# A graph layer with a mixture of experts: 256 fixed nodes through all six experts on TensorE, and two expert tiles fewer

### Which function is being tuned?

```python
def _L0_ffn_ref(features, router_w1, router_b1, router_w2, router_b2, expert_w1, expert_b1, ...):   # features = layernorm(x)
    rh = relu(features @ router_w1 + router_b1)
    expert_logits = softmax(rh @ router_w2 + router_b2)
    top_w, top_i = top_k(expert_logits, 2)                       # 2 of 6 experts
    routing_weights = softmax(top_w)
    h1 = relu(einsum('bsd,edh->bseh', features, expert_w1) + expert_b1)     # 256 -> 256
    h2 = relu(einsum('bseh,ehf->bsef', h1, expert_w2) + expert_b2)          # 256 -> 256
    expert_out = einsum('bsef,efo->bseo', h2, expert_w3) + expert_b3        # 256 -> 256
    sel = take_along_axis(expert_out, top_i[:, :, :, None], axis=2)
    return sum(sel * routing_weights[..., None], axis=2)
x = x + _L0_ffn_ref(layernorm(x)[None], ...)[0]
```

### What was edited?

The 256 nodes of columns 22 and 23 get no slots: their hits are set to zero and their positions to -1. Instead TensorE computes all six experts for them, straight from `x2T` and the weights: four experts among the products of routing, between the last logits and the turning of the tables, and two at the start of `run_experts`, around the first transpose. ScalarE takes the ReLUs and copies the rows of results out of PSUM, mixed with its 50 copies of `hi1`. VectorE adds bias and weighted rows to x during tiles 4 to 9. `SLOTC` goes from 54 to 50, so 22 tiles of two columns and 6 of one remain. The gates are computed ahead of the wait for `owner_done`. The last sum leaves out the two columns.

```diff
+ALLJ = range(22, 24)
+ALLN = len(ALLJ) * P
+ALLORDER = (("up", 0), ("up", 1), ("mid", 0), ("up", 2), ("rows", 0), ("mid", 1), ("up", 3), ("rows", 1), ("mid", 2),
+            ("rows", 2), ("mid", 3), ("rows", 3), ("up", 4), ("up", 5), ("mid", 4), ("mid", 5), ("rows", 4), ("rows", 5))
+ALLCOUNT = {at: n + 1 for n, at in enumerate(ALLORDER)}
+AHEAD = 4
-SLOTC = (2 * N + NEXP * (P - 1)) // P
+SLOTC = (2 * (N - ALLN) + NEXP * (P - 1)) // P
...
+class AllExperts:
+    def layer(self, e, n, ps):
+        for o in range(DC):
+            for c in range(DC):
+                lo = (n * DC + c) * D + o * P
+                src = self.routed["x2T"][:, 1, c, W - ALLN:W] if n == 0 else self.h[0][:, e % 2, c, :]
+                last = self.nc.tensor.matmul(ps[:, o * ALLN:(o + 1) * ALLN], self.wts["ew12"][:, e, lo:lo + P], src,
+                                             start=(c == 0), stop=(c == DC - 1))
+        return last
+    def relu(self, e, n, ps):
+        bias = self.wts[("eb1", "eb2")[n]]
+        for o in range(DC):
+            last = self.nc.scalar.activation(self.h[n][:, e % 2, o, :], ps[:, o * ALLN:(o + 1) * ALLN], ACT.Relu, bias=bias[:, e, o:o + 1])
+        return last
+    def rows(self, e, ps):
+        for j in range(len(ALLJ)):
+            for c in range(DC):
+                last = self.nc.tensor.matmul(ps[:, j * D:(j + 1) * D], self.h[1][:, e % 2, c, j * P:(j + 1) * P], self.wts["ew3"][:, e, c, :],
+                                             start=(c == 0), stop=(c == DC - 1))
+        return last
+    def keep(self, e, ps):
+        return self.nc.scalar.copy(self.routed["every"][:, e, :, :].rearrange("p j d -> p (j d)"), ps[:, 0:len(ALLJ) * D])
...
 # route_nodes
+    psUp, psMid, psRows = psX, psR, psY[1][1]
...
 # ScalarE
+        def up_relu(e):
+            act.wait_ge(all_product, max(ALLCOUNT["up", e], ALLCOUNT["mid", e - 2] if e >= 2 else 0))
+            nodes.relu(e, 0, psUp[e % 2]).then_inc(all_taken, 1)
...
+        def second_hot(lo, hi):
+            act.wait_ge(hi_ready, 1)
+            for i in range(lo, hi):
+                nc.scalar.activation(hi1[:, 1, i, :], hi1[:, 0, i, :], ACT.Copy, scale=float(i + 1)).then_inc(hiA_ready, 1)
         act.wait_ge(arg_ready, 1)
         nc.scalar.activation(le[:], lg[:], ACT.Exp).then_inc(exp_ready, 1)
+        up_relu(0)
+        up_relu(1)
+        mid_relu(0)
         act.wait_ge(arg_ready, 2)
         nc.scalar.activation(ew[:], dw[:], ACT.Exp).then_inc(exp_ready, 1)
-        act.wait_ge(hi_ready, 1)
-        for i in range(2 * NT):
-            nc.scalar.activation(hi1[:, 1, i, :], hi1[:, 0, i, :], ACT.Copy, scale=float(i + 1)).then_inc(hiA_ready, 1)
+        up_relu(2)
+        keep_rows(0)
+        mid_relu(1)
+        up_relu(3)
+        keep_rows(1)
+        mid_relu(2)
+        keep_rows(2)
+        second_hot(0, 12)
+        mid_relu(3)
+        second_hot(12, 24)
+        keep_rows(3)
+        second_hot(24, 2 * NT)
...
 # TensorE
         logits(*chunks[-1])
+        pe.wait_ge(r_relu, CHUNKS)
+        up(0)
+        up(1)
+        mid(0)
+        up(2)
         pe.wait_ge(consts, 3)
         pe.wait_ge(hits_ready, 1)
         flat = hits[:].rearrange("p e j -> p (e j)")
         nc.tensor.matmul(psRank[:, 0:NEXP * NT], before[:], flat, start=True, stop=True)
         nc.tensor.matmul(psTot[:, 0:NEXP * NT], ones[:], flat, start=True, stop=True).then_inc(ranked, 1)
+        rows(0)
+        mid(1)
+        up(3)
+        rows(1)
+        mid(2)
+        rows(2)
+        mid(3)
+        rows(3)
         pe.wait_ge(hiP_ready, 1)
...
 # VectorE
-        nc.vector.tensor_scalar(hits[:, :, NT - 1], hits[:, :, NT - 1], valid[:, 0:1], None, ALU.mult).then_inc(hits_ready, 1)
+        c.mark(nc.vector.memset(hits[:, :, ALLJ.start:ALLJ.stop], 0.0))
+        c.mark(nc.vector.tensor_scalar(hits[:, :, NT - 1], hits[:, :, NT - 1], valid[:, 0:1], None, ALU.mult))
+        c.join()
+        apart(dve, hits_ready)
...
+        c.mark(nc.vector.memset(pos[:].rearrange("p (k j) -> p k j", k=2)[:, :, ALLJ.start:ALLJ.stop], -1.0))
...
+        dve.wait_ge(exp_ready, 2)
+        c.link(nc.vector.tensor_scalar(dw[:], ew[:], 1.0, None, ALU.add))
+        c.link(nc.vector.reciprocal(gate[:, 0, :], dw[:]))
+        c.link(nc.vector.tensor_tensor(gate[:, 1, :], ew[:], gate[:, 0, :], ALU.mult))
+        every = slice(ALLJ.start, ALLJ.stop)
+        c.link(nc.vector.tensor_tensor(share2[:], hit[:, :, :, every], bcast(gate[:, :, every].unsqueeze(2), [P, 2, NEXP, len(ALLJ)]), ALU.mult))
+        c.mark(nc.vector.tensor_tensor(routed["share"][:], share2[:, 0], share2[:, 1], ALU.add))
         dve.wait_ge(owner_done, 1)
...
-        dve.wait_ge(exp_ready, 2)
-        c.link(nc.vector.tensor_scalar(dw[:], ew[:], 1.0, None, ALU.add))
-        c.link(nc.vector.reciprocal(gate[:, 0, :], dw[:]))
-        nc.vector.tensor_tensor(gate[:, 1, :], ew[:], gate[:, 0, :], ALU.mult)
...
 # run_experts, ScalarE
+        for e in ahead:
+            act.wait_ge(all_product, ALLCOUNT["up", e])
+            nodes.relu(e, 0, psA[e % 2]).then_inc(all_taken, 1)
+        for e in ahead:
+            act.wait_ge(all_product, ALLCOUNT["mid", e])
+            nodes.relu(e, 1, psB[e % 2]).then_inc(all_taken, 1)
+        act.wait_ge(all_product, ALLCOUNT["rows", AHEAD])
+        nodes.keep(AHEAD, psE[AHEAD % 2]).then_inc(all_taken, 1)
         keep_T(0)
+        act.wait_ge(all_product, ALLCOUNT["rows", AHEAD + 1])
+        nodes.keep(AHEAD + 1, psE[(AHEAD + 1) % 2]).then_inc(all_taken, 1)
...
 # run_experts, VectorE
+        def add_all(e):
+            if e == 0:
+                dve.wait_ge(all_taken, len(ALLORDER))
+            c.link(nc.vector.tensor_tensor(every[:, e, :, :], every[:, e, :, :], bcast(eb3[:, e:e + 1, :], [P, len(ALLJ), D]), ALU.add))
+            for n, j in enumerate(ALLJ):
+                c.mark(nc.vector.scalar_tensor_tensor(xN[:, j, :], every[:, e, n, :], share[:, e, n:n + 1], xN[:, j, :], ALU.mult, ALU.add))
...
             if i >= 1:
                 rows_out(i - 1, e[i - 1])
+            if 4 <= i < 4 + NEXP:
+                add_all(i - 4)
...
 # run_experts, TensorE
+        for e in ahead:
+            nodes.layer(e, 0, psA[e % 2]).then_inc(all_product, 1)
+        for e in ahead:
+            pe.wait_ge(all_taken, ALLCOUNT["up", e])
+            nodes.layer(e, 1, psB[e % 2]).then_inc(all_product, 1)
+        pe.wait_ge(all_taken, ALLCOUNT["mid", AHEAD])
+        nodes.rows(AHEAD, psE[AHEAD % 2]).then_inc(all_product, 1)
         transpose(0)
+        pe.wait_ge(all_taken, ALLCOUNT["mid", AHEAD + 1])
+        nodes.rows(AHEAD + 1, psE[(AHEAD + 1) % 2]).then_inc(all_product, 1)
```

More of the change, by code:

```diff
@@ L1338, in columns_up_to, with __init__ @@
     return sum(len(slot_columns(j)) for j in range(i % ring, i + 1, ring))
+class AllExperts:
+    def __init__(self, nc, wts, routed, h1, h2):
+        self.nc, self.wts, self.routed, self.h = nc, wts, routed, (h1, h2)
+    def layer(self, e, n, ps):
[19 more added lines that the diff above has]
+        return self.nc.scalar.copy(self.routed["every"][:, e, :, :].rearrange("p j d -> p (j d)"), ps[:, 0:len(ALLJ) * D])
 def route_nodes(nc, a, io, keep, wts, routed):
@@ L1353, in route_nodes @@
     x2 = a.sb("x2", [P, 2, MC, D])
-    x2T = a.sb("x2T", [P, 2, DC, W])
+    x2T = routed["x2T"]
+    h1 = a.sb("all_h1", [P, 2, DC, ALLN])
+    h2 = a.sb("all_h2", [P, 2, DC, ALLN])
     rh = a.sb("rh", [P, 2, W])
@@ L1417, in route_nodes @@
     ones = a.sb("ones", [P, P], BF16)
+    share2 = a.sb("share2", [P, 2, NEXP, len(ALLJ)])
     psY = [[a.ps(f"psY{k}{i}", [P, 512]) for i in range(2)] for k in range(2)]
@@ L1423, in route_nodes @@
     psRank, psTot, psOwner = psY[0][0], psY[0][1], psY[1][0]
+    psUp, psMid, psRows = psX, psR, psY[1][1]
+    nodes = AllExperts(nc, wts, routed, h1, h2)
     chain = a.sem("chain")
@@ L1451, in route_nodes @@
     owner_done = a.sem("owner_done")
+    all_product, all_taken = routed["all_product"], routed["all_taken"]
     block = a.ctx.enter_context(nc.Block())
@@ L1539, in _, with mid_relu, keep_rows @@
             router_relu(m, k, tiles)
+        def up_relu(e):
+            act.wait_ge(all_product, max(ALLCOUNT["up", e], ALLCOUNT["mid", e - 2] if e >= 2 else 0))
+            nodes.relu(e, 0, psUp[e % 2]).then_inc(all_taken, 1)
+        def mid_relu(e):
+            act.wait_ge(all_product, max(ALLCOUNT["mid", e], ALLCOUNT["rows", e - 2] if e >= 2 else 0))
+            nodes.relu(e, 1, psMid).then_inc(all_taken, 1)
+        def keep_rows(e):
+            act.wait_ge(all_product, ALLCOUNT["rows", e])
+            nodes.keep(e, psRows).then_inc(all_taken, 1)
+        def second_hot(lo, hi):
+            act.wait_ge(hi_ready, 1)
+            for i in range(lo, hi):
+                nc.scalar.activation(hi1[:, 1, i, :], hi1[:, 0, i, :], ACT.Copy, scale=float(i + 1)).then_inc(hiA_ready, 1)
         act.wait_ge(arg_ready, 1)
         nc.scalar.activation(le[:], lg[:], ACT.Exp).then_inc(exp_ready, 1)
+        up_relu(0)
```

(47 more changed lines are left out.)

### Where does the old version spend its time?

One profiled execution on the slowest core, in us unless ns is written; L12 is line 12 of the kernel. 1 busy time (PEld: TensorE's weight loads), 2 busy tenths in 40 slices (PEclk: granted clock), 3 DMA queues, 4 the chain that ended last, 5 costly groups with the idle time before them and its releaser, 6 DMA issues. The chain is left out here.

```text
span 1078.5 us, 17237 instructions
## 1 busy us (share of the span) xinstructions
PE 796.3 (74%) x3650; PEld 509.5 (47%) x3650; DVE 690.0 (64%) x1805; ACT 512.7 (48%) x1267; POOL 535.0 (50%) x574
## 2 busy tenths in 40 slices
PE   3998348657878776877777773879977439999960
PEld 1565224334544444444444442434445228888850
DVE  6566549758989888887787887951238552222227
ACT  3432767546777665766666630212226224444430
POOL 0111777777777777777777712200000025777740
PEclk9999559979899999999898997989988759999995
DMA  5011784444444444444444410072002112222229
GB/s 178 25 50 48 184 180 111 110 117 109 118 109 109 119 109 114 115 113 114 114 109 113 110 46 1 0 249 75 0 1 79 44 30 74 93 94 93 88 66 350
DMA packets 64712, 106.76 MB, mean 99 GB/s; under 512 B 17935, under 2 KB 46122, under 8 KB 64618
## 3 DMA queue, kind: packets, MB, share of 16 engines
q0 software_dynamic: 24864, 69.61, 23.6%
q1 hardware_dynamic: 38886, 36.12, 10.4%
q10 hardware_dynamic: 868, 0.00, 0.0%
HBM read 87.94 MB, written 16.94 MB: 97 GB/s over the span
## 5 line engine op out<-in xcount | busy, mean ns | idle before, releaser
L603 POOL DMA_INDIRECT steps_rows<-node_table,plan_step_srcI x410 | 391.6, 955 | 133.6 <-issue 120.8
L1009 PE MATMUL steps_psHome<-steps_rows,steps_hotHome 128*128 128x272 f32 x832 | 296.3, 465 | 70.3 <-DVE edges_home L795 43.1
L795 DVE TENSOR_TENSOR edges_home<-edges_home,steps_psHome 128x272 f32 x416 | 179.8, 432 | 88.6 <-PE steps_psHome L1009 60.4
L1009 PEld LDWEIGHTS steps_psHome<-steps_rows,steps_hotHome 128*128 128x128 f32 x832 | 145.8, 209 | 156.1 <-DVE edges_home L795 95.7
L668 ACT ACTIVATE steps_away<-plan_iota,plan_negRel 128x128 bf16<-128x128 f32 x416 | 131.9, 389 | 0.0
L874 DVE TENSOR_TENSOR steps_rows<-steps_rows,steps_psExp 128x1024 f32<-128x1024 f32 x104 | 126.2, 1214 | 0.3 <-ACT steps_psExp L697 0.3
L1840 POOL DMA_INDIRECT experts_xg<-x_rows,dense_gatherI x54 | 61.2, 1133 | 94.5 <-POOLq L2028 78.3
L705 ACT CAST steps_hotHome<-steps_hot 128x512 f32<-128x512 bf16 x104 | 64.2, 617 | 63.3 <-PE steps_psHome L1009 63.3
L1846 POOL DMA_INDIRECT expert_rows<-experts_zo,dense_scatterI x54 | 53.4, 989 | 36.1 <-DVE experts_zo L1905 28.8
L691 ACT COPY steps_hotT<-steps_psHot 128x512 bf16<-128x512 bf16 x104 | 55.7, 586 | 27.6 <-PE steps_psHot L966 27.6
L254 PE MATMUL project_psQKV<-nodes_wqkv,project_xnT_ring 128*128 128x512 f32 (+1 forms) x200 | 68.6, 486 | 0.0
(11 more groups left out here) (330 smaller groups left out, 1265.8 us busy)
## 6 DMA issues: line engine op xcount, KB each, us to landing
edges_x_rows<-node_table SPq DMA_DIRECT2D x768, 1.0 KB
steps_rows<-node_table,plan_step_srcI POOLq DMA_INDIRECT x410
experts_z<-expert_rows SPq DMA_DIRECT2D x12, 512.0 KB, 8.2
node_table<-project_qkv SPq DMA_DIRECT2D x25, 132.0 KB, 1.7
edges_x_rows<-in_x_dram SPq DMA_DIRECT2D x1, 3072.0 KB
dense_xN<-in_x_dram SPq DMA_DIRECT2D x1, 3072.0 KB
dense_ew<-in_L_ffn_expert_w_dram SPq DMA_DIRECT2D x4, 768.0 KB
x_rows<-route_x SPq DMA_DIRECT2D x6, 512.0 KB, 2.9
```

The lines of the kernel that those rows point to most:

```text
L603: pool.indirect_dma_start(rows[b % RING][:, s, 0:ROW], None, io["table"], bass.IndirectOffsetOnAxis(plan["srcI"][:, b * SB + s:b * SB + s ...
L795: nc.vector.tensor_tensor(h, h, psHome[(k * SB + s) % BANKS][:, 0:HOME], ALU.add).then_inc(home_added, 1)
L1009: nc.tensor.matmul(psHome[(k * SB + s) % BANKS][:, 0:HOME], hotHome[:, s // G % 2, s % G, :], rows[k][:, s, :], start=True, stop=True).the ...
```

### How long did it take before?

| what | value |
|---|---|
| median of 3 runs | 1082.82 us (1080.29 to 1085.16) |
| the profiled execution, its own time | 1080.23 us |
| its span in the profile | 1078.5 us |
| TensorE clock granted, mean of the span | 0.892 |
| TensorE (PE) busy | 796.3 us, 74% |
| VectorE (DVE) busy | 690.0 us, 64% |
| ScalarE (ACT) busy | 512.7 us, 48% |
| GpSimd (POOL) busy | 535.0 us, 50% |

### Faster or slower?

Run time went down by 0.97%.

| | before | after |
|---|---|---|
| median | 1082.13 us (4 runs, 1080.29 to 1085.16) | 1072.01 us (4 runs, 1070.16 to 1073.34) |
| ratio | 1 | 0.9903, 95% interval 0.9874 to 0.9931 |
| span of the profiled execution | 1078.5 us | 1071.5 us |
| TensorE busy | 796.3 us | 826.0 us |

The account below looks back on a forecast made before the run. VectorE's routing chain and the first gather bound the stretch before the first transpose, TensorE the tile loop. Terms -11.2 - 1.6 + 1 + 3 = -8.8 us gave 1074 us, between 1070 and 1080.

Parts of the forecast that it names:

- what a tile is worth: Tile loop, paced by TensorE: one tile of two columns takes 5.62 us, so two removed save 11.2 us.
- the products in routing are hidden: Routing: twelve products go into TensorE's waits of 7.62 and 12.81 us, overrunning by some 4 us.
- when ScalarE's copies end: Turning of the tables: ScalarE's copies, now broken up, should end about when they did before.
- how much of TensorE's wait the two experts ahead can use: Before the first transpose: their 10.4 us were set against 8.98 us of TensorE waiting.
- The removed tiles and adds: Tile loop and end: two two-column tiles save 11.2 us, four weighted adds at the end 1.6 us.
- Routing: Last logits to first gather: 1 us longer, less the gates taken off its end.
- The first four products: Routing, before ranking: 6.9 us of products fit into TensorE's 7.62 us of waiting.
- The other eight: Routing, before the tables: 13.8 us of products fill the 12.81 us wait, overrunning by some 4 us with ScalarE between.
- The two experts ahead: Start of the second block: they delay the first transpose; 3 us, with the clock there partly low.
- The dip of the clock at the boundary: Between the two blocks: a clock dip expected only around there, otherwise 2.4 GHz through routing; part of the 3 us.
- The other side: Both stretches at 1.2 GHz: 31 us of products become 62 us, about 1100 us; slower by over 0.5% given 0.06.

### Why was the prediction right?

The forecast was 1074 us (1070 to 1080), as a sum of -8.8 us; the kernel took 1072.01 us, and the part of the trace that the change touches became shorter by 9.03 us. Its mechanism held: what a tile is worth, and that the products in routing are hidden. That the sum came out within 0.3 us is partly luck, for its terms missed in opposite ways: routing came out 1.9 us better than its +1 us, the two experts ahead 0.9 us and the removed tiles and adds 0.8 us worse than forecast. Two of its steps were wrong: when ScalarE's copies end, and how much of TensorE's wait the two experts ahead can use. The medians lie 10.1 us apart, 1.1 more than the stretches; that is less than the executions differ ahead of the change (below).

**The main cause.** Two tiles of two columns, 11.2 us of a loop that TensorE paces, are traded for 31 us of products, of which 20.8 us (four of the six experts) lie in stretches in which TensorE waited for VectorE's routing anyway. With no expert computed for the 256 nodes the routing took 29.20 us from the first step behind the logits to the copy of the slots' owners (the node of each slot), with four of them 29.07 to 29.08 us. With all six moved to the start of the expert block, where TensorE waits for only some 6 us, the kernel took 1094.43 us, 0.93% above the kernel before instead of 0.97% below it. So the place of the work makes the gain, not its amount.

**The removed tiles and adds** (11.2 and 1.6 us forecast). One tile still takes 5.62 us. From the first tile's second layer to the first full add at the end the kernel became 10.39 us shorter: 0.85 us of the two tiles were given back. The chain of waits runs through three landings of gathers there (3.97, 3.48 and 3.68 us), among the six one-column tiles, and through two before (2.79 and 3.69 us). In the kernels with no expert, with four, or with extra products over the boundary of the blocks the same stretch gave 0.3 to 0.5 us back, with all six at the start of the second block 1.1 us. So what is given back varies between 0.3 and 1.1 us over kernels with the same tiles; that the gathers' landings cause it wasn't tested. The adds became 1.58 us shorter.

**Routing** (forecast: 1 us longer, less the gates taken off its end). The first four products fitted in: TensorE's idle time before ranking fell from 7.62 to 0.67 us. The other eight overran; counted from the first step behind the logits, the tables began at 24.4 instead of 20.8 us, 3.6 us later where 4 had been expected. That this costs little was right, as the first half of the tables waited for VectorE until its last part, and TensorE was at the higher level of its clock. The step that ScalarE's copies would end about when they did before was wrong: they ended 28.66 us behind the same mark instead of 25.23, 3.4 us later, and became what the second half waits for. Against the kernel before this cost nothing, because TensorE ran that half at 1.00 and followed each copy, and was done 0.2 us behind the last (878.43 and 878.19 us); before, at 0.50, it was the product that came last. But it took back what the clock gave: the 50 small products of that half took 2.25 us, where the 40 ahead of them took 1.19 us at the same clock, by which 50 would take about 1.5 us (an estimate). Up to the first gather routing became 0.86 us shorter. Of that 0.69 us lie between the copy of the slots' owners and the gather (3.61 us before, 2.92 after), mainly the gates, which are now computed while VectorE waits.

**The two experts ahead** (3 us forecast). They held the first tile up by 3.89 us. The forecast set their 10.4 us against the whole 8.98 us for which TensorE had waited before. That step was wrong, since the wait begins in the first block: in the kernel after TensorE stays idle for 2.47 us, until the second block starts on it at 880.90 us. The first gather starts at 881.52 us and takes some 5.3 us to land (5.29 us before, 5.26 and 5.23 in the kernels with no expert and with four), so the room was about 5.9 us, an estimate from these. The dip of the clock at the boundary was named but priced too low: the clock fell to 0.50 just before 879 us, 0.4 us behind the last small product, and was back at 1.00 only just before 886 us, so that the first two layers took 6.01 us instead of 3.45. In all 12.9 us of products met 5.9 us of room, 7 us too much. About 3.1 us of that came back, which the forecast didn't count: before, the first tile itself had run at 0.50, and now it ran at 1.00, its transposes in 0.44 instead of 1.13 us and its first layer in 1.74 instead of 3.37, with ScalarE's copy between them (0.59 us) hidden beneath a product.

In the kernel with eight more instructions of TensorE over the idle 2.5 us the clock stayed at 1.00, the two layers took 3.69 us, and the delay fell by 2.3 us, to 1.6 us. So the price of the low clock is measured. That those instructions kept it high isn't shown: with the two experts ahead left out and no such instructions the clock stayed at 1.00 for 3.2 us behind the last small product, past the point at which the second block starts (2.5 us behind it). The Trainium skill, "TensorE: Matmul & The Clock Gate", section "HAM oscillation — how this bites in real kernels", says that a wait between stretches of products can throttle the array again, so that the next stretch starts at the low clock. This case's traces agree: 0.50 at the first products behind the boundary, and in the kernel before 0.50 from 850 to 876 us of routing and under the first tile.

**The other side** (about 1100 us if the clock stays at 1.2 GHz in both stretches). It didn't come about: from 849.1 to 880.6 us the granted clock was 0.97 on average, where the same work of routing before had 0.58. The products themselves kept it up: with all six experts moved out of routing it was 0.52 there. And with the clock high they stayed at 1.73 us each.

**What isn't explained by the change.** The six profiled executions reached the first step behind the logits at 847.50 to 851.15 us, in code that is the same in all. That spread of 3.7 us is over a third of the whole gain, so medians of four runs alone don't tell terms of 1 to 2 us; they were read from marks in the trace. In the first pair it goes with TensorE's granted clock in the attention layer over the edges (0.97 before and 0.90 after between 300 and 400 us), but not over all six: a kernel with 0.86 in that stretch reached the step at 848.70 us, one with 0.93 at 851.15 us. The cause is open.

### What carries over to other kernels?

A serial stretch on one engine is free room for another, here for 20.8 of the 31 us of products that save 13 us of tiles and adds elsewhere, if the work needs nothing that the stretch produces and is ordered so that each piece ends before the next product of the chain is due. Before adding such work, list for each gap its length from the moment at which the added work can start (here 5.9 of 8.98 us), the price of a product at the clock that it will find, and who ends last in it; the same work outside the gap turned a gain of 1.0% into a loss of 0.9%. And look at the clock behind a short idle stretch: here 2.5 us of idling were followed by products that took 2.3 us longer than at the high clock.

### What did the runs show of the hardware that was not expected?

How long TensorE had idled when the granted clock fell was not the same each time. In the kernel before it was 1.00 in each microsecond from 877 to 880 us and fell just behind 880 us, over 3 us behind the last small product, which ended at 876.7 us. In the kernel after it fell between 878 and 879 us, where its mean was 0.89, and the last product had ended at 878.43 us; there TensorE had been busy for 25.6 of the 31.5 us of routing, against 6.2 of 32.4 us before. It was low again for all of 879 to 885 us, although the first layers ahead had started at 880.90 us. What TensorE had done doesn't tell the two apart: with the two experts ahead left out it was busy for the same 25.6 of 31.5 us of routing, its last small product ended at 877.58 us, and the clock fell only at about 880.8 us, 3.2 us behind it.
